# A Mamba stage in which GpSimd makes u x B for three of sixteen states, and three pieces of side work stand later in the round

**Profiler page.** How to read it: one execution, slowest core, us unless ns; L and a number is a source line. 1 busy time by engine, 2 the same in 40 slices (tenths; PEclk the granted TensorE clock), 3 DMA queues, 4 the chain that set the end, 5 groups by cost and what they waited for, 6 DMA issues and landing times.

```text
span 3540.3 us, 35660 instructions
## 1 busy us (share of the span) xinstructions
PE 2872.3 (81%) x8824; PEld 1485.7 (42%) x8824; DVE 2847.2 (80%) x2968; ACT 1904.7 (54%) x3518; POOL 1699.7 (48%) x836
## 2 busy tenths in 40 slices
PE   4888658888888888888888888888888876888875
PEld 2666423333333333333333333333333332777654
DVE  2655649999999999999999999999999996444456
ACT  2455446566565656566565656656565653444322
POOL 0000016666666666666666666666666663000022
PEclk7777679999999999999999999999999998777688
DMA  8000002222222222322222222223222222000012
GB/s 264 0 0 0 36 18 67 69 61 69 76 71 65 65 67 62 81 68 66 67 63 79 69 68 62 69 62 80 70 66 66 62 70 86 24 7 6 7 36 65
DMA packets 118375, 211.54 MB, mean 60 GB/s; under 512 B 15651, under 2 KB 109208, under 8 KB 117603
## 3 DMA queue, kind: packets, MB, share of 16 engines
q10 hardware_dynamic: 93440, 159.88, 18.0%
q1 hardware_dynamic: 22038, 46.21, 4.2%
q0 software_dynamic: 2752, 4.04, 0.4%
HBM read 182.35 MB, written 28.22 MB: 59 GB/s over the span
## 4 chain that ended last, share of the span: by engine, by line
PE 52%; DVE 31%; issue 10%; ACT 5%; DMA 1%; DVEq 1%; POOL 0%; SPq 0%; POOLq 0%; ACTq 0%
PE ps L936 14%; DVE arena L1964 13%; DVE ps L1956 10%; PE ps L892 6%; PE ps L927 2%; PE ps L1096 2%; PE ps L950 2%; PE ps L943 2%; PE ps L973 2%; PE ps L900 2%; PE ps L918 2%; PE ps L908 2%; PE ps L1084 2%; PE ps L781 2%; DVE arena L1972 1%
## 5 line engine op out<-in xcount | busy, mean ns | idle before, releaser
L1628 POOL TENSOR_TENSOR arena<-arena 128x968 f32<-128x968 f32 x640 | 1455.0, 2273 | 832.7 <-DVE arena L1964 820.0
L1964 DVE TENSOR_TENSOR_SCAN arena<-arena,ps 128x968 f32<-128x968 f32 x640 | 1387.6, 2168 | 16.6
L936 PE MATMUL ps<-arena,ident 128*128 128x484 f32 x2560 | 1149.2, 572 | 46.7 <-DVE arena L1972 45.7
L1430 ACT ACTIVATE arena<-arena,nega 128x480 f32<-128x480 f32 x1280 | 816.5, 686 | 485.4 <-DVE arena L1964 445.8
L1956 DVE TENSOR_TENSOR ps<-arena,ps 128x968 f32<-128x968 f32 x640 | 748.4, 1169 | 104.3 <-PE ps L927 84.3
L936 PEld LDWEIGHTS ps<-arena,ident 128*128 128x128 f32 x2560 | 486.0, 191 | 441.6 <-issue 362.0
L927 PE MATMUL ps<-arena,sel 128*128 128x484 bf16 x640 | 239.2, 374 | 338.4 <-DVE ps L1956 338.4
L927 PEld LDWEIGHTS ps<-arena,sel 128*128 128x128 bf16 x640 | 61.4, 96 | 715.6 <-DVE ps L1956 682.7
L892 PE MATMUL ps<-arena,wk 128*128 128x484 f32 x640 | 290.2, 576 | 5.8 <-ACT arena L1360 5.8
L1647 POOL DMA_INDIRECT s_rows<-arena x32 | 34.3, 1072 | 373.6 <-DVE arena L2155 366.2
L1594 POOL PARTITION_ALL_REDUCE arena<-arena x1 | 0.4, 381 | 405.6 <-DVE arena L1889 405.6
(11 more groups left out here) (321 smaller groups left out, 3997.9 us busy)
## 6 DMA issues: line engine op xcount, KB each, us to landing
arena<-c_rows ACTq DMA_DIRECT2D x640, 242.0 KB, 3.3
s_rows<-xs SPq DMA_DIRECT2D x1, 17424.0 KB, 48.5
arena<-w_dram SPq DMA_DIRECT2D x2, 2048.0 KB, 10.3
wp<-layers_dram SPq DMA_DIRECT2D x5, 518.0 KB, 4.1
wo<-layers_dram SPq DMA_DIRECT2D x5, 514.5 KB, 4.1
wk_rows<-arena SPq DMA_DIRECT2D x10, 256.0 KB, 2.0
wk<-wk_rows SPq DMA_DIRECT2D x5, 512.0 KB, 5.5
arena<-moe_rows_dram SPq DMA_DIRECT2D x1, 2560.0 KB, 18.2
```

Of the source, the lines that this page charges most:

```text
L936: mm = nc.tensor.matmul(bank(Y + i), ident[:], gq[:, n % DB, i, :], start=(n == 0), stop=False)
L1430: a = nc.scalar.activation(dA[:, n % DB, i, :].rearrange("p (b t) -> p b t", b=GB)[:, :, 1:T], dt[:, par, i, :].rearrange("p (b t) -> p b ...
L1628: nc.gpsimd.tensor_tensor(gq[:, n % DB, :, :], hs[:, n % DB, :, :], cb[:, n % DB:n % DB + 1, :].to_broadcast([P, 2, N]), ALU.mult)\
L1964: nc.vector.tensor_tensor_scan(hs[:, n % DB, :, :].rearrange("p i t -> p (i t)"), dA[:, n % DB, :, :].rearrange("p i t -> p (i t)"), db, 0 ...
```

**Old kernel.**

- median of 3 runs: 3541.66 us (3531.39 to 3544.62)
- profiled execution: 3542.18 us, span 3540.3 us
- mean granted TensorE clock: 0.918 of full speed
- busy share of the span: TensorE 81%, VectorE 80%, ScalarE 54%, GpSimd 48%
- 600 to 3050 us (in the Mamba stage), busy of 2450.0 us: TensorE 2057.37, VectorE 2246.31, ScalarE 1469.95, GpSimd 1567.61 us; granted clock 0.99
- one round, 1512.3 to 1573.8 us: 61.5 us

**Computes.**

```python
def _mamba(x, in_w, conv_w, conv_b, xproj_w, dtproj_w, dtproj_b, A_log, D_skip, out_w):
    xin, z = jnp.split(x @ in_w.T, 2, axis=-1)
    xp = jnp.pad(xin, ((0, 0), (CONV - 1, 0), (0, 0)))
    xc = jax.nn.silu(conv_b + sum((conv_w[:, k] * xp[:, k:k + Ls, :] for k in range(CONV))))
    dbl = xc @ xproj_w.T                                  # dt rows, 16 rows of B, 16 rows of C
    dt = jax.nn.softplus(dtr @ dtproj_w.T + dtproj_b)
    dA = jnp.exp(dt[..., None] * -jnp.exp(A_log))
    dBx = dt[..., None] * Bs[:, :, None, :] * xc[..., None]
    # h = dA_t * h + dBx_t ; y_t = sum over the 16 states of h * C_t
    y = (ys + D_skip * xc) * jax.nn.silu(z)
    return y @ out_w.T
for d in range(DEPTH):                                    # 5 layers
    x = _mamba(_ln(x), ...) + x
    h = jax.nn.gelu(_ln(x) @ mlp_w1[d].T + mlp_b1[d], approximate=False)
    x = h @ mlp_w2[d].T + mlp_b2[d] + x
```

**Modification.** For states 4, 8 and 12 neither the broadcast of B on TensorE nor the product u x B on VectorE is made. The 16 rows of B go to DRAM in float32 beside the 16 rows of C; a DMA on ScalarE's queue spreads the row of B over the partitions into `bb`, GpSimd multiplies it with u into `pdb`, both in SBUF, four states ahead, and the scan reads `pdb` in place of `db`. `pdb` and `bb` have one buffer each, in room that earlier preparation left. TensorE's broadcast for the state after one of the three moves up to the place of the one left out. The last product of the small network goes from slot 9.5 to 10.5, so behind the dt product, the second residual on VectorE from 11 to 12, and dt on VectorE from 12 to 12.5, so behind scan 12. In the attention and in the FP8 block some counters are merged, with the same order of work; that part of the diff is left out.

```diff
@@ counters and buffers of the Mamba stage
-        C_ROW = 48
+        BC_ROW = 32
+        PSET = (4, 8, 12)
+        NP = len(PSET)
+        ORD = [n - sum(p < n for p in PSET) for n in range(STATES + 1)]
+        P_LEAD = 4
...
-        c_rows = nc.dram_tensor("c_rows", (2, STATES, N), F32, kind="Internal").ap()
+        pdb = pin.rearrange("p l c -> p (l c)")[:, 0:2 * N].rearrange("p (i t) -> p i t", i=2)
+        bb = wn.rearrange("p i k d -> p (i k d)")[:, 0:N]
+        bc_rows = nc.dram_tensor("bc_rows", (2, 2 * STATES, N), F32, kind="Internal").ap()
         c_out = count("c_out", 16)
...
-        s_b = count("s_b", STATES)
+        s_b = count("s_b", STATES - NP)
         s_da = count("s_da", STATES)
         s_cb = [count(f"s_cb{k}", 16 * STATES // DB) for k in range(DB)]
-        s_db = count("s_db", STATES, credit=1)
+        s_db = count("s_db", STATES - NP, credit=1)
+        s_bb = count("s_bb", 16 * NP)
+        s_pd = count("s_pd", NP)
...
         SLOT = dict(conv=(0, 1, 6), gates=7.5, in_z=7.5, xproj=8.5, rows=8.5, rest=10, mid=11.5, low=13, dtproj=9.5,
-                    softplus=(10, 10.5, 11), dt=12, u=12,
+                    softplus=(10, 10.5, 11), dt=12.5, u=12,
                     ahead_c=12.5, ahead_sq=13, ahead_v=13.5, ahead_rs=14, ahead_xh=14.5, ahead_xn=15, ahead_conv=15.5,
-                    y=3, out=3.5, x=4, c=4.5, sq=5, v=5.5, rs=6, xh=6.5, mlp1=(7.5, 8), mlp2=9.5, x2=11)
+                    y=3, out=3.5, x=4, c=4.5, sq=5, v=5.5, rs=6, xh=6.5, mlp1=(7.5, 8), mlp2=10.5, x2=12)
@@ TensorE
@@ -923,7 +926,7 @@
                 if n % STATES == 0:
                     pe.wait_ge(p_bc.sem, p_bc.at(j + n // STATES))
                 par, row = (par, n) if n < STATES else (1 - par, n - STATES)
-                pe.wait_ge(s_db.sem, s_db.at(j, n))
+                pe.wait_ge(s_db.sem, s_db.at(j + n // STATES, ORD[n % STATES]))
                 nc.tensor.matmul(bank(BB), sel[:, row, :], bc[:, par, :], start=True, stop=True)\
                     .then_inc(s_b.sem, 1)
@@ -1011,8 +1014,9 @@
                             pre_in_x(j + 2, 0)
 
                 for n in range(STATES):
-                    if n + 1 < STATES or has_pre:
-                        scan_b(j, par, n + 1)
+                    after = n + 2 if n + 1 in PSET else n + 1
+                    if n not in PSET and (after < STATES or has_pre):
+                        scan_b(j, par, after)
                     beside(n)
                     if n >= LAG or has_post:
                         scan_sum(j, n - LAG)
@@ ScalarE
-                nc.scalar.dma_start(c_rows[par], drow[C_ROW:C_ROW + STATES, :]).then_inc(c_out.sem, 16)
+                nc.scalar.dma_start(bc_rows[par], drow[BC_ROW:BC_ROW + 2 * STATES, :]).then_inc(c_out.sem, 16)
...
-                nc.scalar.dma_start(cb[:, n % DB, :], c_rows[par, n].partition_broadcast(P))\
+                nc.scalar.dma_start(cb[:, n % DB, :], bc_rows[par, STATES + n].partition_broadcast(P))\
                     .then_inc(s_cb[n % DB].sem, 16)
+
+            def scan_bb(j, par, k):
+
+                if not (isinstance(j, int) and j == 0 and k == 0):
+                    act.wait_ge(s_pd.sem, s_pd.at(j, k))
+                act.wait_ge(c_out.sem, c_out.at(j))
+                nc.scalar.dma_start(bb[:], bc_rows[par, PSET[k]].partition_broadcast(P)).then_inc(s_bb.sem, 16)
 
@@ -1492,6 +1503,10 @@
                     beside(n)
                     if n + AHEAD < STATES or has_pre:
                         scan_da(j, par, n + AHEAD)
+                    if n + P_LEAD in PSET[1:]:
+                        scan_bb(j, par, PSET.index(n + P_LEAD))
+                    if n == STATES - 1 and has_pre:
+                        scan_bb(j + 1, 1 - par, 0)
                     if n + C_AHEAD < STATES or has_pre:
                         scan_cb(j, par, n + C_AHEAD)
                     beside(n + 0.5)
@@ GpSimd
+            def pool_db(j, par, k):
+
+                pool.wait_ge(p_u.sem, p_u.at(j))
+                pool.wait_ge(s_bb.sem, s_bb.at(j, 16 * (k + 1)))
+                nc.gpsimd.tensor_tensor(pdb[:], u[:, par, :, :], bb.unsqueeze(1).to_broadcast([P, 2, N]), ALU.mult)\
+                    .then_inc(s_pd.sem, 1)
 
             def pool_round(j, par, has_ahead, has_pre, has_post):
                 for n in range(STATES):
@@ -1628,6 +1651,8 @@
                     nc.gpsimd.tensor_tensor(gq[:, n % DB, :, :], hs[:, n % DB, :, :],
                                             cb[:, n % DB:n % DB + 1, :].to_broadcast([P, 2, N]), ALU.mult)\
                         .then_inc(s_gq.sem, 1)
+                    if n + P_LEAD in PSET:
+                        pool_db(j, par, PSET.index(n + P_LEAD))
                     if has_pre and n == SLOT["rest"]:
                         pre_rest(j + 1, 1 - par)
                     if has_pre and n == SLOT["u"]:
@@ -1725,9 +1750,9 @@
@@ VectorE
@@ -1952,18 +1977,21 @@
                 if n == 0:
                     dve.wait_ge(p_u.sem, p_u.at(j))
                 dve.wait_ge(s_h.sem, s_h.at(j, n))
-                dve.wait_ge(s_b.sem, s_b.at(j, n + 1))
+                dve.wait_ge(s_b.sem, s_b.at(j, ORD[n] + 1))
                 nc.vector.tensor_tensor(db.rearrange("p (i t) -> p i t", i=2), u[:, par, :, :],
                                         ps[:, BB:BB + 1, 0:N].to_broadcast([P, 2, N]), ALU.mult)\
                     .then_inc(s_db.sem, 1)
 
             def scan_h(j, n):
-                dve.wait_ge(s_db.sem, s_db.at(j, n + 1))
+                if n in PSET:
+                    dve.wait_ge(s_pd.sem, s_pd.at(j, PSET.index(n) + 1))
+                else:
+                    dve.wait_ge(s_db.sem, s_db.at(j, ORD[n] + 1))
                 dve.wait_ge(s_da.sem, s_da.at(j, n + 1))
                 dve.wait_ge(s_gq.sem, s_gq.at(j, n + 1 - DB))
                 nc.vector.tensor_tensor_scan(hs[:, n % DB, :, :].rearrange("p i t -> p (i t)"),
                                              dA[:, n % DB, :, :].rearrange("p i t -> p (i t)"),
-                                             db,
+                                             pdb.rearrange("p i t -> p (i t)") if n in PSET else db,
                                              0.0, ALU.mult, ALU.add).then_inc(s_h.sem, 1)
 
                 for n in range(STATES):
-                    scan_db(j, par, n)
+                    if n not in PSET:
+                        scan_db(j, par, n)
                     beside(n)
                     scan_h(j, n)
                     beside(n + 0.5)
```

More of the change, by code:

```diff
@@ L270, in audio_tower @@
         xn_ready = count("xn_ready")
-        at_conv = count("at_conv")
-        at_xd = count("at_xd")
         at_proj = count("at_proj", 5)
-        at_kcr = count("at_kcr")
+        at_kcr = count("at_kcr", 2)
         at_q_act = count("at_q_act", 5)
-        at_kcr_out = count("at_kcr_out")
+        at_kcr_out = count("at_kcr_out", 2)
         at_v = count("at_v", 3)
@@ L286, in audio_tower @@
         at_exp = count("at_exp", GB)
-        at_rinv = count("at_rinv")
         at_pt = count("at_pt", GB)
@@ L290, in audio_tower @@
         at_o = count("at_o", GB)
-        at_on = count("at_on")
+        at_on = count("at_on", 2)
         at_st = count("at_st", 4)
-        at_log = count("at_log")
-        at_rstd = count("at_rstd")
+        at_rstd = count("at_rstd", 2)
         at_aff = count("at_aff", 3)
@@ L325, in audio_tower @@
         f_wmax = count("f_wmax")
-        f_wgmax = count("f_wgmax")
         f_mm = count("f_mm")
@@ L725, in pe_project @@
                                           start=(k == 0), stop=(k == 2))
-                mm.then_inc(at_conv.sem, 1)
+                mm.then_inc(at_kcr.sem, 1)
                 for bk, w in ((6, "wk_c"), (4, "wq_c"), (2, "wq_cr"), (3, "wq_d"), (5, "wk_d")):
@@ L739, in pe_project @@
                         mm.then_inc(at_v.sem, 1)
-                pe.wait_ge(at_xd.sem, at_xd.at(g))
+                pe.wait_ge(at_kcr_out.sem, at_kcr_out.at(g, 1))
                 nc.tensor.matmul(ps[:, 1, 0:GB * TD], mat("wk_cr"), xd[:], start=True, stop=True)\
@@ L1271, in act_branch_rstd @@
                 act.wait_ge(at_st.sem, at_st.at(g))
-                nc.scalar.activation(ars[:], amv[:, :, 1], ACT.Ln, bias=eps_c[0:T, :]).then_inc(at_log.sem, 1)
-                act.wait_ge(at_log.sem, at_log.at(g))
+                nc.scalar.activation(ars[:], amv[:, :, 1], ACT.Ln, bias=eps_c[0:T, :]).then_inc(at_rstd.sem, 1)
+                act.wait_ge(at_rstd.sem, at_rstd.at(g, 1))
                 nc.scalar.activation(ars[:], ars[:], ACT.Exp, scale=-0.5).then_inc(at_rstd.sem, 1)
@@ L1524, in _ @@
                 scan_cb(0, 0, n)
+            scan_bb(0, 0, 0)
             mamba_rounds(act, act_round, act_post)
@@ L1594, in _ @@
             nc.gpsimd.partition_all_reduce(fall[:, 1:2], fpair[:, 1:2], P, bass.bass_isa.ReduceOp.max)\
-                .then_inc(f_wgmax.sem, 1)
+                .then_inc(f_gmax.sem, 1)
             pool.wait_ge(f_max.sem, 3)
```

(12 more changed lines are left out.)

**Predicted.** VectorE was taken to set the pace, busy 57.55 of 61.50 us a round. Savings of about 2.0 us a round (3462 us) less a 1.2 us wait left 0.8 us, 32 us in all: 3510 us, range 3460 to 3550.

**After the run.** About level: a run takes 0.38% more time than it did.

The changed kernel took 3547.54 us (median of 20 runs, 3537.62 to 3554.94) and the kernel before 3531.14 us (20 runs, 3522.71 to 3545.23). The ratio is 1.0038, 95% interval 1.0028 to 1.0049: a little slower, where 3510 us and a gain had been forecast. The time lies inside the forecast range of 3460 to 3550 us, near its upper end, but on the other side of the kernel before. The profiled execution took 3551.92 us, span 3549.9 us.

What follows compares the result with a forecast made beforehand.

Steps and rivals of the forecast that it cites:

- Product 4: Ahead of scan 4 VectorE waits for TensorE's output product anyway, so taking u x B away saves 0.
- Product 8: State 8 stands ahead of two waits for TensorE, which take back the 1.17 us saved on VectorE.
- Starting the dt product ahead of the small network's last product: On TensorE, the dt product starts 0.84 us earlier, at 1534.45 when its last input is ready, not 1535.29.
- Product 12: At state 12 VectorE saves the full 1.17 us of u x B each round.
- The hold: Scans with both operands in SBUF exclude GpSimd's product; scan 12 would wait 1.5 us; 1.2 us taken, chance 65%.
- The strongest case named for the other side: Scans blocked at all three states, GpSimd late for the next sums: 1 us more a round, 3580 us; slower 14%.

Runs made afterwards that it cites:

- both repairs: Changed kernel with scans 4, 8 and 12 reading db in PSUM and each scan's wait for its own product last: 3458.46 us, ratio 0.9797.

**Why the prediction was wrong.**

The main cause of the result is a scan that is held off. GpSimd made u x B of states 4, 8 and 12 in SBUF, so that these scans read both operands from SBUF, and such a scan and a GpSimd product did not run at the same time. Scan 12 took 3.86 to 3.99 us in place of 2.17, once a round. With the scans' second operand in PSUM and all else kept (these scans then leave out their own product, which serves the timing alone), a round took 60.22 us and not 62.13: 1.91 us, over 40 rounds about 76 us, which is more than the change had gained. The Trainium skill (SBUF — State Buffer, Who interferes with whom) states it: a VectorE instruction with two SBUF inputs contends with a GpSimd instruction that reads SBUF, and issue order decides who blocks. These traces agree on both points: 3.86 to 3.99 us for the scan that came second, 2.15 us for the one that came first.

Point by point, each against the round of 61.50 us of the kernel before ("product n" is u x B of state n on VectorE, which the change takes away for n = 4, 8 and 12):

- Product 4 was said to save nothing, because VectorE waits there for TensorE's output product. Right. That wait went from 18.5 us to 61.9 us over 36 rounds, 1.2 us a round, the length of the product.
- Product 8 was said to be taken back by the waits for TensorE behind it. Right. The first of them went from 0.39 to 1.57 us. With states 4 and 8 alone on GpSimd a round took 60.95 us, with neither of them and the moved slots kept 60.92 us.
- Starting the dt product ahead of the small network's last product was priced at 0.84 us. The mechanism was right, the size was 0.58 us: with the moved slots alone a round took 60.92 us and the kernel 3497.48 us, ratio 0.9923.
- Product 12 was said to save its full 1.17 us. Right: with all three products gone, the scans' second operand in PSUM and their wait for the product put last, a round took 59.67 us; with only products 4 and 8 gone and the same wait put last it took 60.95 us. That is 1.28 us for product 12.
- The hold was seen, and mis-sized; this is the step that failed first. It was given 65% and worked out as 1.5 us, one GpSimd product of 2.28 us less the whole 0.72 us residual ahead of the scan; then only 1.2 us went into the sum, without a row for the difference. The residual does not come off whole: it starts before scan 11 is through and the scan follows 0.61 us behind its start, so that in most rounds GpSimd's product began only 0.45 us ahead of the scan (0.31 us at the least) and the scan lost 1.7 us (1.8 us at the most) of its own length. In 14 rounds VectorE also waited for ScalarE behind scan 14, and not once the operand was in PSUM. The run with the operand in PSUM puts the whole at 1.91 us.
- Left out altogether: the counter of VectorE's products now grows by 13 a round and no longer shares registers with two others. At six states of sixteen a register operation and one more instruction ran only after the product was done, 0.16 us late each time. With the wait for the product put last, and nothing else changed, a round took 61.45 us and not 62.13, and the kernel 3525.7 us.

The sum with measured terms is -0.58 - 1.17 + 1.91 + 0.55 = +0.71 us a round, where +0.63 was measured; 0.55 us is the price of the late instructions once the hold is gone (60.22 less 59.67 us). The prediction had -0.84 - 1.17 + 1.2 = -0.8 us. Of the 1.4 us between the two, 0.71 us is the hold, 0.55 us the late instructions and 0.26 us the dt product, less about 0.1 us by which product 12 gave more than its price; that the time still fell inside the range is the breadth of the range and not the mechanism. The strongest case named for the other side, all three scans held and 3580 us, was not what happened: in all rounds but the first, where it took 5.04 us, scan 8 started first and was not held, and scan 4 began as GpSimd's product ended (0.17 us before, in the round shown) and lost 0.08 us at most.

A change of 0.63 us in each of 40 rounds is 25 us, and the medians differ by 16 us. The first scan started earlier in the changed kernel's profiled execution (504.5 against 517.6 us). In the eight profiled executions it started at 504.5 to 513.0 us where the counters in the attention were merged, and at 513.2 and 517.6 us where they were not; the granted clock of the first 120 us was 0.86 to 0.87 in the six, 0.79 and 0.77 in the two. That points to the merged counters, but no run changed them alone, so the 9 us stay unexplained.

**What to carry to other kernels.**

Before work moves from a busy engine to one with room, look at where the result is put as well as at who makes it: the product made in SBUF by GpSimd took PSUM out of the scan's operands, and the scan then had to take turns with GpSimd. Where two such operations must meet, let the one on the critical path be ready first: moving one 0.7 us residual behind the scan, with nothing left out, gave back 1.88 us a round (62.13 to 60.25 us, the kernel at 3476.97 us), where taking the operand out of SBUF gave back 1.91. And put the wait that will really block last, so that the register work and the other waits are done by then.

**What the runs showed of the hardware.**

An engine that is held off by the other does not show as idle. It shows as a longer instruction (scan 12 with 3.99 in place of 2.17 us, GpSimd's two products with 6.31 in place of about 4.54 us), so a busy share can rise while no more is done. The groups of the page tell it apart where they are split by operand place: 2756 ns in the mean for the scans with both operands in SBUF, 2170 ns for the others.

The hold cost TensorE some clock as well. TensorE waited for dt ahead of the next centring product, 2.6 us in the mean and 91.1 us from 700 to 2900 us, where it was 30.6 us with the scans' operand in PSUM. In some rounds its granted clock then fell from 2.4 GHz towards 1.2 GHz for some microseconds, in others it did not: behind a wait of 2.58 us in the round below it fell, behind one of 2.71 us at 1603.1 us it stayed. The windows view of the changed kernel, three stretches of 4 us (the granted clock is the third number from the end):

```profile
2408.00:2412.00 4.00, 2.43 (x6) 0.78 (x5) 4.00 (x2) 2.69 (x5) 1.75 (x2) 1.00 0.58 222
2412.00:2416.00 4.00, 2.99 (x6) 1.41 (x7) 3.97 (x3) 1.74 (x3) 4.00 (x2) 0.76 0.07 25
2416.00:2420.00 4.00, 4.00 (x10) 1.59 (x8) 3.60 (x4) 1.47 (x3) 3.77 (x3) 0.81 0.12 37
```

Of the 550 stretches of 4 us from 700 to 2900 us, 25 had a granted clock under 0.95 in the changed kernel and 12 with the wait for the product put last, where scan 12 is held too. In the kernel before, with the slots alone and with the scans' operand in PSUM there was none, and with the second residual behind scan 12, with both repairs and with states 4 and 8 alone, where scan 12 is not held, there were two, one and three. The changed kernel's rounds vary from 61.88 to 62.53 us, and with the scans' operand in PSUM they vary by 0.1 us (60.17 to 60.27).
